# Last expert of a gated mixture: route weights of its second token half multiplied into the hidden units instead of into the product

**Profile.** The page is one execution under the profiler, slowest core; times in us unless marked ns, Lnnn a source line. Parts: engine busy times, 40 slices in busy tenths (PEclk is TensorE's granted clock), DMA queues, the critical chain, the costliest instruction groups (busy, mean ns, idle before and its releaser), DMA issues.

```text
span 116.9 us, 1756 instructions
## 1 busy us (share of the span) xinstructions
PE 110.9 (95%) x578; PEld 93.7 (80%) x578; DVE 83.8 (72%) x174; ACT 81.6 (70%) x120; POOL 73.3 (63%) x74
## 2 busy tenths in 40 slices
PE   5999999999899999999999999999999999999970
PEld 2488778668578899999899999999999999999950
DVE  1473577778779998596985598786677736878891
ACT  0447976359498659978878678887788887788900
POOL 1113488813899505999999999999998603405500
PEclk9999999999999999999999999999999999999999
DMA  3999300320050140296175002200400210000004
GB/s 81 266 300 412 123 0 6 67 115 0 0 179 3 27 158 0 81 317 265 24 318 152 5 0 58 99 0 3 157 0 6 102 55 0 0 0 0 3 0 157
DMA packets 4223, 10.34 MB, mean 88 GB/s; under 512 B 837, under 2 KB 1590, under 8 KB 4214
## 3 DMA queue, kind: packets, MB, share of 16 engines
q1 hardware_dynamic: 3442, 9.65, 24.3%
q10 hardware_dynamic: 772, 0.59, 1.8%
HBM read 9.75 MB, written 0.49 MB: 88 GB/s over the span
## 4 chain that ended last, share of the span: by engine, by line
PE 88%; ACT 4%; DVE 3%; POOL 2%; issue 1%; DVEq 0%; POOLq 0%
PE bank L1072 34%; PE bank L1096 33%; PE bank L918 4%; PE bank L943 2%; PE bank L922 2%; PE bank L934 2%; PE bank L960 2%; POOL wel L343 2%; PE bank L955 2%; PE bank L949 2%; PE bank L968 1%; DVE kf L793 1%; PE bank L1006 1%; ACT L553 1%; PE bank L996 1%
## 5 line engine op out<-in xcount | busy, mean ns | idle before, releaser
L735 DVE TENSOR_TENSOR hidl<-prod,hidh 128x896 fp32r<-128x896 f32 (+1 forms) x37 | 46.2, 1254 | 16.5 <-ACT hidh L506 16.2
L499 ACT ACTIVATE prod<-bank,col_sb 128x896 f32<-128x896 f32 (+1 forms) x37 | 33.7, 910 | 15.1 <-PE bank L1072 13.1
L506 ACT CAST hidh<-prod 128x896 fp32r<-128x896 f32 (+1 forms) x33 | 28.9, 874 | 1.0
L397 POOL TENSOR_TENSOR cf<-cf,kf 128x448 f32<-128x448 f32 x12 | 19.8, 1661 | 12.1 <-DVE kf L793 12.1
L1072 PE MATMUL bank<-xth,weh 128*128 128x448 f32 x64 | 19.3, 370 | 0.6 <-POOL wel L343 0.4
L1096 PE MATMUL bank<-hidh,weh 128*128 128x448 f32 x64 | 19.6, 372 | 0.0
L1096 PE MATMUL bank<-hidl,weh 128*128 128x448 f32 x64 | 19.4, 368 | 0.0
L1096 PE MATMUL bank<-hidh,wel 128*128 128x448 f32 x64 | 19.3, 367 | 0.0
L1072 PE MATMUL bank<-xth,wel 128*128 128x448 f32 x64 | 19.1, 367 | 0.0
L1072 PE MATMUL bank<-xtl,weh 128*128 128x448 f32 x64 | 19.1, 367 | 0.0
L358 POOL CAST weh<-we_sb 128x512 fp32r<-128x512 f32 x12 | 14.3, 1196 | 5.8 <-issue 5.6
(11 more groups left out here) (120 smaller groups left out, 118.5 us busy)
## 6 DMA issues: line engine op xcount, KB each, us to landing
we_sb<-in_w_experts SPq DMA_DIRECT2D x8, 512.0 KB, 3.4
route_b<-route_scratch SPq DMA_DIRECT2D x8, 448.0 KB, 3.7
out<-vf SPq DMA_DIRECT2D x2, 224.0 KB, 1.9
tc<-in_tab_c SPq DMA_DIRECT2D x1, 320.0 KB, 6.5
tb<-in_tab_b SPq DMA_DIRECT2D x1, 230.0 KB, 5.9
back<-in_second SPq DMA_DIRECT2D x1, 224.0 KB, 5.2
front<-in_first SPq DMA_DIRECT2D x1, 137.4 KB
front<-in_first ACTq DMA_DIRECT2D x1, 137.4 KB
```

The costliest lines, as they stand in the source:

```text
L397: gp.tensor_tensor(acc[:, half, :], acc[:, half, :], scaled[:, half, :], ALU.add).then_inc(acc_ok, 1)
L499: act.activation(hid[:, n % 2, places(halves), :], bank[:, banks_of(n, halves), 0:TOK], ACT.Gelu, bias=col_sb[:, P_B1 + n:P_B1 + n + 1]).t ...
L506: act.copy(hidh[:, n % SLOTS, places(halves), :], hid[:, n % 2, places(halves), :]).then_inc(hid_hi_s, 1)
L735: ve.tensor_tensor(hidl[:, n % SLOTS, places(halves), :], hid[:, n % 2, places(halves), :], hidh[:, n % SLOTS, places(halves), :].bitcast( ...
```

**Timings so far.**

- median time (2 runs, 118.47 to 118.66): 118.57 us
- the profiled execution's own time: 118.69 us
- its span, first to last instruction: 116.9 us
- TensorE (PE) busy: 110.9 us, 95%
- VectorE (DVE) busy: 83.8 us, 72%
- ScalarE (ACT) busy: 81.6 us, 70%
- GpSimd (POOL) busy: 73.3 us, 63%
- chain of work that ended last: PE 88%, ACT 4%, DVE 3%, POOL 2%
- granted TensorE clock: 1.0

**Computes.**

```python
h = gelu(einsum('td,edh->eth', xf, W1) + b1[:, None, :])          # E = 8, D = 128, H = 512
expert_out = einsum('eth,ehd->etd', h, W2) + b2[:, None, :]
out = einsum('etd,te->td', expert_out, weights)                   # weights: softmax over the two best, else 0
x = x + tanh(g_ffn[0]) * out
```

**Change tried.** For the second half of tokens of the last expert, VectorE multiplies the gelu's output by the route weights in place, one operation of 128x448 for each of the chunks 28 to 31 (`weighted_hidden`). ScalarE's rounding to the lead of these chunks waits for it (`weighted_ok`). For chunk 31 that is the second half alone. The bias times the route weights is added to `acc` earlier by VectorE (`last_bias`, one operation, behind chunk 26's rest), and GpSimd waits for it before it adds expert 5's second half. At the end the second half needs one addition behind the last product, straight from PSUM; it is done in two pieces of 224 columns, one stored from SyncE's queue and the other from ScalarE's. The first half ends as before.

```diff
--- before.py
+++ after.py
@@ -200,6 +200,7 @@
         in_route = [sem(f"route_weights_{e}") for e in range(E)]
         lead_s, lead_p, we_split = sem("weights_lead_by_scalar"), sem("weights_lead_by_pool"), sem("weights_split")
         h_mm, gelu_ok, hid_ok = sem("hidden_products"), sem("gelu_done"), sem("hidden_split")
+        weighted_ok, base_ok = sem("hidden_weighted"), sem("last_bias_in_the_sum")
         hid_hi_s, hid_hi_v = sem("hidden_lead_by_scalar"), sem("hidden_lead_by_vector")
         x2t_mm, x2t_ok, x2_in = sem("x2_turned"), sem("x2_turned_in_sbuf"), sem("x2_in_the_sum")
         y_expert, scaled_ok, acc_ok = sem("expert_products"), sem("expert_taken"), sem("experts_summed")
@@ -213,6 +214,7 @@
         LEAD_BY_SCALAR, EARLY = 2, 3
         PIECE = 128
         LAST = E * HC - 1
+        PARTS = (slice(0, TOK // 2), slice(TOK // 2, TOK))
 
         def spectra(t):
             return t.rearrange("p (b s f) -> p b s f", s=2, f=NF)
@@ -319,10 +321,11 @@
                              .broadcast_to([D, 2 * TOK])).then_inc(in_route[e], 16)
                 if e >= 1 and e + RING + EARLY - 1 < E:
                     load_expert(e + RING + EARLY - 1)
-            for half in range(2):
-                sp.wait_ge(sum_ok, half + 1)
-                sp.dma_start(out[:, half, :], o_sb[:, half, :]).then_inc(stored, 16)
-            sp.wait_ge(stored, 32)
+            sp.wait_ge(sum_ok, 1)
+            sp.dma_start(out[:, 0, :], o_sb[:, 0, :]).then_inc(stored, 16)
+            sp.wait_ge(sum_ok, 2)
+            sp.dma_start(out[:, 1, PARTS[0]], o_sb[:, 1, PARTS[0]]).then_inc(stored, 16)
+            sp.wait_ge(stored, 48)
 
         @block.gpsimd
         def _(gp):
@@ -394,6 +397,8 @@
 
                 for half in range(2):
                     gp.wait_ge(scaled_ok, 2 * e + half + 1)
+                    if e == E - 3 and half:
+                        gp.wait_ge(base_ok, 1)
                     gp.tensor_tensor(acc[:, half, :], acc[:, half, :], scaled[:, half, :], ALU.add).then_inc(acc_ok, 1)
                     if e == 1:
                         gp.wait_ge(x2t_ok, half + 1)
@@ -501,6 +506,8 @@
 
             def lead_of_hidden(n, halves):
                 act.wait_ge(gelu_ok, unit(n, halves[-1]))
+                if n >= LAST + 1 - HC and halves != A:
+                    act.wait_ge(weighted_ok, n - LAST + HC)
                 if n >= SLOTS:
                     act.wait_ge(y_expert, unit(n - SLOTS, halves[-1]))
                 act.copy(hidh[:, n % SLOTS, places(halves), :], hid[:, n % 2, places(halves), :]).then_inc(hid_hi_s, 1)
@@ -580,6 +587,8 @@
                 chunk(n, AB)
             chunk(LAST, A)
             chunk(LAST, B_)
+            act.wait_ge(sum_ok, 3)
+            act.dma_start(out[:, 1, PARTS[1]], o_sb[:, 1, PARTS[1]]).then_inc(stored, 16)
 
         @block.vector
         def _(ve):
@@ -782,6 +791,21 @@
                 ve.scalar_tensor_tensor(out=route[:, :, :].rearrange("p e i -> p i e"), in0=lexp[:, :, :], scalar=tanh_g[0:PT, 1:2],
                                         in1=linv[:, :].unsqueeze(2).broadcast_to([PT, NT, E]),
                                         op0=ALU.mult, op1=ALU.mult).then_inc(route_ok, 1)
+
+            def weighted_hidden(n):
+
+                ve.wait_ge(gelu_ok, unit(n, 1))
+                ve.wait_ge(in_route[E - 1], 16)
+                ve.tensor_tensor(hid[:, n % 2, 1, :], hid[:, n % 2, 1, :], route_b[:, (E - 1) % ROUTES, 1, :],
+                                 ALU.mult).then_inc(weighted_ok, 1)
+
+            def last_bias():
+
+                ve.wait_ge(in_route[E - 1], 16)
+                ve.wait_ge(acc_ok, 2 * (E - 4))
+                ve.scalar_tensor_tensor(out=acc[:, 1, :], in0=route_b[:, (E - 1) % ROUTES, 1, :],
+                                        scalar=col_sb[:, P_B2 + E - 1:P_B2 + E], in1=acc[:, 1, :],
+                                        op0=ALU.mult, op1=ALU.add).then_inc(base_ok, 1)
 
             def take_expert(e, half):
 
@@ -899,16 +923,23 @@
             takes = {HC * (e + 1) + 1 + half: [(e, half)] for e in range(1, E - 2) for half in range(2)}
             takes.update({2 * HC: [(0, 0), (0, 1)], HC * (E - 1): [(E - 2, 0), (E - 2, 1)]})
             for n in range(HC, LAST):
+                if n >= LAST + 1 - HC:
+                    weighted_hidden(n)
                 rest_of_hidden(n, AB)
+                if n == HC * (E - 2) + 2:
+                    last_bias()
                 for e, half in takes.get(n, ()):
                     take_expert(e, half)
             rest_of_hidden(LAST, A)
+            weighted_hidden(LAST)
             rest_of_hidden(LAST, B_)
-            for half in range(2):
-                take_expert(E - 1, half)
-                ve.wait_ge(scaled_ok, 2 * (E - 1) + half + 1)
-                ve.wait_ge(acc_ok, 2 * (E - 2))
-                ve.tensor_tensor(o_sb[:, half, :], acc[:, half, :], scaled[:, half, :], ALU.add).then_inc(sum_ok, 1)
+            take_expert(E - 1, 0)
+            ve.wait_ge(scaled_ok, 2 * E - 1)
+            ve.wait_ge(acc_ok, 2 * (E - 2))
+            ve.tensor_tensor(o_sb[:, 0, :], acc[:, 0, :], scaled[:, 0, :], ALU.add).then_inc(sum_ok, 1)
+            ve.wait_ge(y_expert, product_of(LAST, 1))
+            for part in PARTS:
+                ve.tensor_tensor(o_sb[:, 1, part], bank[:, 7 - 2 * ((E - 1) % 2), part], acc[:, 1, part], ALU.add).then_inc(sum_ok, 1)
 
         @block.tensor
         def _(pe):
```

**After the run.** Change in run time: +3.1%.

The changed kernel took 122.27 us (median of 11 runs, 121.67 to 122.92; one more execution took 121.19) against 118.59 us for the kernel before (10 runs). The ratio is 1.031, 95% interval 1.027 to 1.035, which is 3.7 us more; 2.9 us more were forecast. Ratios and their intervals are of fast executions alone; of the profiles shown, only that of the first experiment is of a slow one (120.32 us).

The account below looks back on a forecast made before the run. TensorE was taken to bound the kernel up to its last product, VectorE behind it. 3.6 us later, 0.5 back and perhaps 0.2 from the store made 2.9 us more: 121.5 us, between 120.5 and 122.2.

Parts of the forecast that it names:

- The prediction's mechanism: Last expert's chunks: multiply 0.62, lead 0.94, rest 1.09 run one after the other, 2.65 us where TensorE needs 2.48.
- two takes of 1.28 us: VectorE in chunk 28: two takes, 1.28 us, come on top of the chunk's 2.65 us.
- TensorE's slack of two chunks: Last expert's products: the slack is used up, so TensorE stalls; were it to absorb the multiplications, the time is 118.0 us.
- the slowing beside GpSimd: VectorE's operations from chunk 28 on: running beside GpSimd's additions adds about 0.6 us.
- The sum: Whole kernel: 3.6 us later at the last rests, 0.5 back, perhaps 0.2 from the store; 2.9 us more.
- the start of the loop: First multiplication, chunk 28: starts near 103.25, pushed back by the added bias and chunk 27's rest of 1.70 us.
- the store: Behind the last addition: the smaller last store saves perhaps 0.2 us.
- The end itself: Last rest to last addition: four last VectorE operations take 2.1 us instead of 2.6, 0.5 us saved.

Follow-up runs that it names:

- the first experiment: The changed kernel with the four multiplications written to a tile of their own, the lead not waiting and the products not using them: 119.07 us, ratio 1.004.

**Why the prediction named the right cause and came out too low.**

The main cause of the 3.7 us is that ScalarE's rounding of the gelu's output to its lead now waits for VectorE's multiplication. That puts VectorE twice into each of the last expert's four chunks (multiplication, and rest behind the lead): multiplication, lead and rest come one behind the other, and only the next gelu still runs beside the rest. From the start of chunk 28's gelu to the end of the last rest it took 14.05 us, where it took 9.88 us before. With the same multiplications made on the side, so that the lead did not wait for them, the ratio to the kernel before was 1.004 instead of 1.031: 3.2 us are the wait. The added work costs some 1.3 us even so (1.004 with it on the side, 0.993 without the multiplications), and the new end gives back about 0.8 us (0.993). The traces, from the start of chunk 28's gelu to the end of the span, give 2.8, 1.2 and 0.6 us for the three.

**The prediction's mechanism held.** It said that multiplication, lead and rest would run one step after the other, that two takes of 1.28 us would lie in this loop, and that TensorE's slack of two chunks would be used up. In the trace the lead begins 0.08 us behind each multiplication, the rest 0.03 us behind each lead, and TensorE waited 0.88 us for chunk 30's lead. The takes cost about what was said: moved into the time in which VectorE waits for the lead, with GpSimd's additions cut as well, they gave back 1.18 us.

**The step that failed: the slowing beside GpSimd.** The sum held 0.6 us for it. It was 1.2 us: the multiplications of chunks 28 and 29 ran beside GpSimd's additions to the running sum and took 1.24 and 1.20 us, those of chunks 30 and 31 took 0.62 us each. With these additions cut to one column all took 0.62 us, and that stretch fell from 14.05 to 12.86 us. So the last rest came 14.05 us behind the start of chunk 28's gelu, and not 13.48 us (102.02 to 115.5), as forecast: 0.57 us more. A row of the kernel before had shown a rest of 1.70 us beside such an addition, against 1.09 us, so the number for one slowed operation was at hand; two such operations in the loop were counted as one. The prediction had a second one, but put it ahead of the loop, on chunk 27's rest, and let the loop start 1.23 us behind chunk 28's gelu (103.25). In the changed kernel that rest began 0.15 us before the addition and kept its 1.07 us; the addition was slowed, and the first multiplication paid. The loop started when the gelu had ended, 1.05 us behind its start, and it did so with the additions cut, too. So a start set 0.18 us too late hid part of the missing 0.6 us; the rest of the 0.57 us, some 0.15, is not traced to one operation.

**The second miss: the store.** The prediction took 0.2 us off for a smaller last store. No row had shown such a gain, and none came: the span ended 2.47 us behind the last addition, where it had been 2.36 us. From issue to landing a store of 224 KB took 1.9 us before, and the two of 112 KB took 1.9 and 2.0 us, so half the size did not make it shorter. This is 0.3 us of the difference.

**The end itself was a little better than forecast**: from the last rest to the last addition it took 1.86 us instead of 2.64, so 0.78 us were saved instead of the 0.5 us of the sum (the two half-wide additions took 0.68 us together, not 0.8). What saved it is not what the change's words suggest, though. The half-wide additions did not start behind the last product: that product's last multiplication began at 115.63 and took 0.47 us, while VectorE was busy until 116.83 with the first half's take and addition, which it had begun right behind the last rest. The gain is VectorE's shorter list.

Together +0.57, +0.3 and -0.28 make 0.6 us more than the 2.9 us forecast, 3.5 us, as the traces differ; 3.7 us were measured, with an interval of 3.2 to 4.2 us. The range ended 0.07 us below the median, far less than that interval, and it came so near partly by luck: the end and the start of the loop missed the other way.

**To carry to other kernels.**

An operation that is put between two steps of another engine can cost that engine's wait, and the waits of all that stands behind it in order, and not only its own busy time: here four multiplications of 0.62 us cost 4.5 us beside the same kernel without them, and 1.3 us where the lead did not wait for them. Before moving work off the end into a loop, add up the loop as a chain (here 0.62 + 0.94 + 1.09 us against TensorE's 2.48) and look at what else stands in each engine's list between its links; the same takes were free in a wait here and paid in full beside it, as long as the GpSimd additions that they set off met nothing in the loop (with these additions in place, moving the takes gave back 0.64 us of 1.2). Where another engine slows an operation in the chain, count each such meeting by its own row.

**What the runs showed of the hardware.**

**Where VectorE reads two SBUF tiles beside a GpSimd addition, the one that came second was slowed.** Timeline of GpSimd in the changed kernel:

```profile
101.38 1.94 POOL L402 TENSOR_TENSOR cf<-cf,kf 128x448 f32<-128x448 f32 x1 [2.22 <-DVE kf L817]
106.62 2.63 POOL L402 TENSOR_TENSOR cf<-cf,kf 128x448 f32<-128x448 f32 x2 [3.30 <-DVE kf L817]
```

An addition that came first took 1.15 or 1.16 us. The first of these began at 101.38, when VectorE's rest (101.23 to 102.30) was running. The rest kept its 1.07 us and the addition took 1.94; VectorE's next operation, the multiplication at 102.57, then took 1.24 us instead of 0.62 and ended 0.49 us behind the addition's end at 103.32. Each ended 0.13 us sooner than if its whole work had come behind the operation that held it up. The two takes, which read PSUM and one SBUF tile, took 1.27 us in the changed kernel, where the second ran beside GpSimd, and 1.27 us with GpSimd's additions cut. The Trainium skill, page "SBUF — State Buffer", section "SBUF: two separate sides", says that a VectorE operation with two SBUF inputs and a GpSimd operation that reads SBUF lock a shared pair of ports against each other: the one that starts first holds it for the whole instruction, and the other is blocked. The trace agrees to within the 0.13 us, by the 1.94 and 1.24 us of operations that came second, and by the takes, which were not slowed.

**TensorE's pace differs between executions at one granted clock.** Windows of the kernel before, then of the changed kernel (length, busy time and number of matmuls, weight loads, VectorE, ScalarE, GpSimd, granted clock, DMA):

```profile
85.00:98.00 13.00, 13.00 (x65) 11.81 (x64) 8.74 (x9) 10.38 (x11) 7.14 (x4) 1.00 0.11 37
```

```profile
85.00:98.00 13.00, 13.00 (x66) 12.05 (x65) 9.53 (x9) 10.58 (x12) 7.04 (x5) 1.00 0.12 37
```

TensorE is busy throughout and the granted clock is 1.00 in both, but in the steady part a chunk took 2.48 us in the one (gelu starts 97.06, 99.54, 102.02) and 2.43 us in the other (96.66, 99.09, 101.52), with the same TensorE instructions. Among the other kernels three kept 2.48 us there and two 2.43. The pace also changed within an execution: in the kernel before, gelus began 2.43 us apart from 49.83 to 57.12 and 2.48 us apart from 59.86 on, and in the changed kernel 2.48 us apart from 50.30 to 57.74 and 2.43 or 2.44 us apart after that, all at a granted clock of 1.00. What sets it stayed open. Over sixteen chunks it makes 0.8 us, which is why the text compares stretches that begin at chunk 28's gelu, and ratios, and not spans.
